# Adding a scan's residual by transfers into a DRAM copy, with the bound and the eviction taken by ScalarE

### Which function is being tuned?

```
xn = _layernorm(x, axis=-1)
x = x + L0_attn(xn, ...) + L0_ffn(xn, ...)      # the scan stage of the kernel
xn = _layernorm(x, axis=-1)
x = x + L1_attn(xn, ...) + L1_ffn(xn, ...)

# L0_attn
xp = einsum('bsd,pd->bsp', x, W_xproj)
delta = softplus(einsum('bsr,dr->bsd', xp[..., :64], W_dt) + b_dt)
h = h * exp(delta * A) + x_t * delta * B         # over s, for 16 states n
y_t = sum_n h * C
return y + x * D
# L0_ffn: xn times a real and an imaginary matrix, plus bias
```

### What was edited?

x is copied to x2_scr by four DRAM-to-DRAM transfers at the start of the scan. The bound `min(z + b, 88)` becomes `88 - relu(88 - b - z)`: ACT does the relu from PSUM (at n = 10), and its next Exp undoes the sign. ACT also copies the turned sums from PSUM to xp_s (at n = 6), and Pool issues, at n = 8, a transfer with an adding operation into x2_scr. SP loads the first 8 tiles of the next stage during the second half of the scan.

```diff
 def scan_sync(P, sp):
     for n in range(16):
         c_load(P, sp, 0, n)
-    for u in range(8):
-        x2_piece(P, sp, u)
+    x2_copy(P, sp)
     for n in range(16):
         c_load(P, sp, 1, n)
-        if n == 7:
-            x2_piece(P, sp, 8)
-    ...
-    sp.wait_ge(P.sem("x2_out"), 16 * 16)
+    for i in range(2):
+        sp.wait_ge(P.sem(f"x2_out{i}"), 16 * 4)
+    sp.wait_ge(P.sem("sc_dBx"), 16 * 13)
+    for i in range(8):
+        xc_load(P, sp, i)
+    for i in range(2):
+        sp.wait_ge(P.sem(f"x2_out{i}"), 16 * 8)
...
+def x2_copy(P, sp):
+    for i in range(4):
+        sp.dma_start(out=P.d["x2_scr"][i * 512:(i + 1) * 512, :],
+                     in_=P.d["x"][i * 512:(i + 1) * 512, :]).then_inc(P.sem("x2_base"), 16)
+
+def x2_store(P, pool, u):
     hf, dc = u // 8, u % 8
+    pool.wait_ge(P.sem("sc_x2"), u + 1)
+    if u == 0:
+        pool.wait_ge(P.sem("x2_base"), 64)
+    pool.dma_start(out=P.d["x2_scr"][hf * HF:(hf + 1) * HF, dc * 128:(dc + 1) * 128].rearrange("(j p) m -> p j m", p=128),
+                   in_=slot(P.t["xp_s"], u % 2, HF).rearrange("p (j m) -> p j m", j=8),
+                   accum_op=Alu.add).then_inc(P.sem(f"x2_out{u % 2}"), 16)
...
+def scan_pre(P, act, u):
+    ...
+    act.activation(P.t["dz_s"][:], P.bank(6, 2), Act.Relu, bias=P.t["w_b88"][:, dc:dc + 1],
+                   scale=-1.0).then_inc(P.sem("dt_pre"), 1)
+    act.drain()
 def scan_delta(P, act, u):
-    act.wait_ge(P.sem("dt_pre"), u + 1)
-    act.activation(P.t["dz_s"][:], P.t["dz_s"][:], Act.Exp)
+    act.activation(P.t["dz_s"][:], P.t["dz_s"][:], Act.Exp, bias=P.t["w_b88"][:, 8:9], scale=-1.0)
...
+        if n == 6 and u >= 1:
+            scan_x2(P, act, u - 1)
+        if n == 10 and u < 15:
+            scan_pre(P, act, u + 1)
...
+def scan_x2(P, act, u):
+    act.wait_ge(P.sem("sc_zt"), u + 1)
+    if u >= 2:
+        act.wait_ge(P.sem(f"x2_out{u % 2}"), 16 * (u // 2))
+    act.copy(slot(P.t["xp_s"], u % 2, HF), P.bank(6, 2)).then_inc(P.sem("sc_x2"), 1)
...
-def scan_pre(P, dve, u):
-    ...
-    dve.tensor_scalar(P.t["dz_s"][:], P.bank(6, 2), P.t["w_bdt"][:, dc:dc + 1], 88.0,
-                      Alu.add, Alu.min).then_inc(P.sem("dt_pre"), 1)
-def scan_x2(P, dve, u):
-    ...
-    dve.tensor_tensor(xp, xp, P.bank(6, 2), Alu.add).then_inc(P.sem("sc_x2"), 1)
...
 def scan_gpsimd(P, pool):
...
+        if n == 8 and u >= 1:
+            x2_store(P, pool, u - 1)
+    x2_store(P, pool, 15)
 def lnc_sync(P, sp):
-    for i in range(NT):
-        if i >= 8:
-            sp.wait_ge(P.sem("lnc_normed"), i - 7)
...
+    for i in range(8, NT):
+        sp.wait_ge(P.sem("lnc_normed"), i - 7)
+        xc_load(P, sp, i)
```

More of the change, by code:

```diff
@@ L129 @@
     ("c_ls", 128, 4, F32, 11680), ("rp_sc", 128, 4, F32, 11712), ("bn6", 128, 24, F32, 11776),
-    ("nmr", 128, 16, F32, 11872), ("mh", 64, 8, F32, 11936), ("dneg", 64, 64, BF16, 11968),
+    ("nmr", 128, 16, F32, 11872), ("mh", 64, 8, F32, 11936), ("dneg", 64, 64, BF16, 11968), ("w_b88", 128, 9, F32, 12096),
     ("xnT", 128, 8 * T, BF16, 12 * K), ("xpb", 96, T, BF16, 84 * K),
@@ L476, in c_load, with xc_load @@
                  ).then_inc(P.sem(f"bc_in{n}"), 16)
[L479 to L483, removed]
-    hf, dc = u // 8, u % 8
[L485 to L494, removed]
+def xc_load(P, sp, i):
+    sp.dma_start(out=slot(P.t["xc"], i % 8, DM),
+                 in_=P.d["x2_scr"][i * 128:(i + 1) * 128, :]).then_inc(P.sem(f"xc_in{i % 8}"), 16)
+def x2_copy(P, sp):
[3 more added lines that the diff above has]
+def x2_store(P, pool, u):
+    hf, dc = u // 8, u % 8
+    pool.wait_ge(P.sem("sc_x2"), u + 1)
[4 more added lines that the diff above has]
+                   accum_op=Alu.add).then_inc(P.sem(f"x2_out{u % 2}"), 16)
 def scan_dt(P, pe, u):
@@ L592, in scan_tensor @@
     scan_turn(P, pe, 15)
+def scan_pre(P, act, u):
+    dc = u % 8
+    if u == 0:
+        act.wait_ge(P.sem("b88_in"), 1)
+    act.wait_ge(P.sem("dt_mm"), u + 1)
+    if u >= 2:
+        act.wait_ge(P.sem("sc_zt"), u - 1)
+    act.activation(P.t["dz_s"][:], P.bank(6, 2), Act.Relu, bias=P.t["w_b88"][:, dc:dc + 1],
+                   scale=-1.0).then_inc(P.sem("dt_pre"), 1)
+    act.drain()
 def scan_delta(P, act, u):
-    act.wait_ge(P.sem("dt_pre"), u + 1)
-    act.activation(P.t["dz_s"][:], P.t["dz_s"][:], Act.Exp)
+    act.activation(P.t["dz_s"][:], P.t["dz_s"][:], Act.Exp, bias=P.t["w_b88"][:, 8:9], scale=-1.0)
     act.drain()
@@ L613, in scan_scalar @@
     t = P.t
+    scan_pre(P, act, 0)
     scan_delta(P, act, 0)
@@ L632, in scan_scalar @@
             diag_tile(P, act, 1, s).then_inc(P.sem("diag1_done"), 1)
+    scan_x2(P, act, 15)
+def scan_x2(P, act, u):
+    act.wait_ge(P.sem("sc_zt"), u + 1)
+    if u >= 2:
+        act.wait_ge(P.sem(f"x2_out{u % 2}"), 16 * (u // 2))
+    act.copy(slot(P.t["xp_s"], u % 2, HF), P.bank(6, 2)).then_inc(P.sem("sc_x2"), 1)
 def scan_carry(P, act, s):
@@ L665, in scan_z @@
                              P.t["w_dcol"][:, dc:dc + 1], P.bank(4, 2), Alu.mult, Alu.add).then_inc(P.sem("sc_z"), 1)
-def scan_x2(P, dve, u):
-    dve.wait_ge(P.sem("sc_zt"), u + 1)
-    dve.wait_ge(P.sem(f"xp_in{u % 2}"), 16 * (u // 2 + 1))
-    xp = slot(P.t["xp_s"], u % 2, HF)
-    dve.tensor_tensor(xp, xp, P.bank(6, 2), Alu.add).then_inc(P.sem("sc_x2"), 1)
 def scan_vector(P, dve):
     t = P.t
-    scan_pre(P, dve, 0)
+    dve.memset(t["w_b88"][:, 8:9], 88.0)
+    dve.tensor_scalar(t["w_b88"][:, 0:8], t["w_bdt"][:], -1.0, 88.0, Alu.mult, Alu.add).then_inc(P.sem("b88_in"), 1)
     scan_u(P, dve, 0)
@@ L683, in scan_vector @@
             scan_z(P, dve, u - 1)
[L684 to L687, removed]
         if n == 12 and u < 15:
@@ L700, in scan_vector @@
     scan_z(P, dve, 15)
-    scan_x2(P, dve, 15)
 def scan_gpsimd(P, pool):
@@ L857, in lnc_sync @@
 def lnc_sync(P, sp):
-    for i in range(NT):
-        if i >= 8:
-            sp.wait_ge(P.sem("lnc_normed"), i - 7)
-        sp.dma_start(out=slot(P.t["xc"], i % 8, DM),
-                     in_=P.d["x2_scr"][i * 128:(i + 1) * 128, :]).then_inc(P.sem(f"xc_in{i % 8}"), 16)
+    for i in range(8, NT):
+        sp.wait_ge(P.sem("lnc_normed"), i - 7)
+        xc_load(P, sp, i)
     call_load(P, sp, 0)
```

### What did one profiled run look like?

One profiled execution on the slowest core, in us unless ns is written; L12 is line 12 of the kernel. 1 busy time (PEld: TensorE's weight loads), 2 busy tenths in 40 slices (PEclk: granted clock), 3 DMA queues, 4 the chain that ended last, 5 costly groups with the idle time before them and its releaser, 6 DMA issues.

```text
span 2219.3 us, 31277 instructions; the slowest of 8 cores (2194.0 to 2219.3 us)
## 1 busy us (share of the span) xinstructions
PE 1606.3 (72%) x9379; PEld 724.2 (33%) x9379; DVE 1695.4 (76%) x1554; ACT 1088.1 (49%) x1638; POOL 1175.2 (53%) x561
## 2 busy tenths in 40 slices
PE   1215766766666762787879887887759899958999
PEld 1113333433333332333332222222214344443444
DVE  6877999999999996599978878898826888860111
ACT  2536666665455442445438789999922333320000
POOL 5166888888888881244455545655513555540000
PEclk8657787787897885889995778889859999988999
DMA  5415110122100108678543333433349333226542
GB/s 154 141 50 95 29 30 20 29 64 61 34 25 20 39 10 204 128 162 184 137 114 94 97 89 110 114 97 103 107 95 192 80 78 78 58 57 158 146 131 93
DMA packets 251509, 205.67 MB, mean 93 GB/s; under 512 B 158289, under 2 KB 206994, under 8 KB 251218
## 3 DMA queue, kind: packets, MB, share of 16 engines
q1 hardware_dynamic: 229570, 193.81, 33.7%
q0 software_dynamic: 20912, 8.72, 3.6%
q10 hardware_dynamic: 864, 1.15, 0.2%
HBM read 112.68 MB, written 58.26 MB: 77 GB/s over the span
## 4 chain that ended last, share of the span: by engine, by line
PE 31%; DVE 22%; issue 11%; ACT 10%; DVEq 9%; DMA 5%; POOL 4%; SPq 4%; POOLq 2%; ACTq 1%
DVE h_s L697 12%; PE ps L1468 7%; PE ps L1380 6%; ACT prob L1260 4%; PE ps L1168 3%; DVEq L738 3%; PE ps L1189 3%; PE ps L1472 3%; POOL hc_s L711 3%; DVEq L766 3%; ACT dA_s L627 2%; DMA swp<-raw 2%; PE ps L1192 2%; DVEq L1048 2%; POOLq L208 2%
## 5 line engine op out<-in xcount | busy, mean ns | idle before, releaser
L711 POOL TENSOR_TENSOR hc_s<-h_s,C_b 128x1024 bf16<-128x1024 f32 x256 | 549.6, 2147 | 115.4 <-DVE h_s L697 89.4
L1260 ACT ACTIVATE prob<-ps,shf_s 128x512 bf16<-128x512 f32 (+3 forms) x640 | 351.7, 656 | 41.8 <-PE ps L1172 28.0
L627 ACT ACTIVATE dA_s<-delta_b,w_acol 128x1024 bf16<-128x1024 bf16 x256 | 291.3, 1141 | 136.1 <-DVE h_s L697 135.0
L786 POOL TENSOR_TENSOR q_w<-q_r,q_ns 128x1024 bf16<-128x1024 f32 (+1 forms) x132 | 247.6, 1876 | 184.6 <-DVE q_r L769 167.9
L535 PE MATMUL ps<-diag,uT_s 128*128 128x128 bf16 x2048 | 187.9, 246 | 209.6 <-DVE h_s L697 207.4
L750 POOL TENSOR_TENSOR q_v<-q_v,q_rs 128x1024 f32<-128x1024 f32 (+1 forms) x84 | 201.7, 2402 | 245.6 <-DVE q_rs L742 245.5
L697 DVE TENSOR_TENSOR_SCAN h_s<-dA_s,carry,ps 128x1024 f32<-128x1024 bf16 x128 | 289.7, 2325 | 8.2 <-PE ps L535 7.9
L697 DVE TENSOR_TENSOR_SCAN h_s<-dA_s,ps 128x1024 f32<-128x1024 bf16 x128 | 282.8, 2264 | 16.0 <-PE ps L535 14.6
L535 PEld LDWEIGHTS ps<-diag,uT_s 128*128 128x128 bf16 x2048 | 147.8, 111 | 336.2 <-issue 333.4
L769 DVE SCALAR_TENSOR_TENSOR q_r<-q_sq,q_v 128x1024 f32<-128x1024 f32 (+1 forms) x84 | 187.2, 2229 | 12.6 <-issue 1.0
L1380 PE MATMUL ps<-wg_b,xqT 128*128 128x512 bf16 (+1 forms) x768 | 170.7, 366 | 30.4 <-DMA xqT<-xq_scr 18.3
(11 more groups left out here) (139 smaller groups left out, 2419.7 us busy)
## 6 DMA issues: line engine op xcount, KB each, us to landing
q_v<-w_gate SPq DMA_DIRECT2D x22, 512.0 KB, 4.0
q_v<-w_up SPq DMA_DIRECT2D x22, 512.0 KB, 4.0
hq_scr<-q_w SPq DMA_DIRECT2D x40, 256.0 KB, 2.2
xa<-x SPq DMA_DIRECT2D x16, 512.0 KB, 9.9
C_b<-c_scr SPq DMA_DIRECT2D x32, 256.0 KB, 6.5
xp_s<-x SPq DMA_DIRECT2D x16, 512.0 KB, 4.8
x_scr<-xp_s SPq DMA_DIRECT2D x16, 512.0 KB, 3.2
xc<-x_scr SPq DMA_DIRECT2D x16, 512.0 KB, 10.6
```

The source lines that it names most:

```text
L627: act.activation(slot(t["dA_s"], s % 3, HF), slot(t["delta_b"], u % 2, HF), Act.Exp, scale=t["w_acol"][:, dc * 16 + n:dc * 16 + n + 1]).th ...
L711: pool.tensor_tensor(slot(P.t["hc_s"], s % 5, HF), slot(P.t["h_s"], s % 3, HF), slot(P.t["C_b"], n, HF), Alu.mult).then_inc(P.sem("sc_hc"), 1)
L786: pool.tensor_tensor(blocks(slot(P.t["q_w"], k % 3, 1024)[:, 0:w], w), blocks(slot(P.t["q_r"], k % 2, 1024)[:, 0:w], w), ns, Alu.mult).the ...
L1260: act.activation(slot(P.t["prob"], (2 * V + hh) % 8, 512)[:, lo:512], P.bank(2 * (V % 2) + hh)[:, lo:512], Act.Exp, bias=P.t["shf_s"][:, c ...
```

### How fast was the old version?

| what | us |
|---|---|
| time, median of 3 runs | 2224.16 (2223.71 to 2229.65) |
| the profiled execution's own time | 2220.8 |
| its span, slowest core (core 3) | 2219.3 |
| busy in the span: PE / DVE / ACT / Pool | 1606.3 / 1695.4 / 1088.1 / 1175.2 |
| busy between 210 and 500 us (scan): PE / DVE / ACT / Pool | 200.88 / 278.65 / 191.77 / 243.72 of 290 |
| granted clock of TensorE, 210 to 500 us | 0.80 |

### What did the forecast say?

The prediction took DVE to set the scan's pace, its scans of 2.3 us running nearly back to back. 2224 us, less 19 for the bound, plus 4 for the ends, gave 2209 us, between 2192 and 2225.

### What happened to the run time?

New time over old: 1.0145, so slower.

The changed kernel took 2257.07 us (median of 4 runs, 2252.11 to 2265.84) and the kernel before 2226.9 us beside it; the ratio is 1.0145, with a 95% interval of 1.01 to 1.0189. The median of 2226.9 us counts one run of 2309.53 us in which the cores of one die ran at a lower clock; ratios, and the times of the table further down, leave such runs out.

What follows compares the result with a forecast made beforehand.

Steps and rivals of the forecast that it cites:

- Pool's 15 issues would be swallowed by its idle time: In the scan's blocks, on Pool: the 15 added transfer issues were to fit into Pool's idle time, at no cost.
- The bound's move to ACT: Scan, DVE: taking off the bound (1.258 us, 15 times, 18.9 us) was to gain about 19 us; PE not late there.
- Moving the addition off DVE: Scan, DVE: taking off the addition (1.195 us, 16 times, 19.1 us) gains nothing; DVE waits 1.2 us longer for PE.
- this copy fits into the wait for PE: Scan, ACT: about 2.4 us more work per block, with its copy fitting into DVE's wait for PE.
- both ends of the scan: Scan's ends: first addition waits for the copy of x, last adding transfer slower than plain store's 3.2 us; 4 us together.
- The rival that was named: Scan: 512 KB adding transfers take 55 us, ACT waits about 20 us in 14 blocks, near 2485 us; slower side 0.11.

### Why was the prediction wrong?

**The main cause.** The kernel became 1.45% slower because Pool's issue of the adding transfer, at step n = 8 of a block, put Pool late and left its next products overlapping, and DVE's `scan_u` (u = delta times x, at n = 12) had to stand until Pool's run of products was through: 4.07 to 4.29 us in 13 blocks against 0.72 to 0.79 us before, 44 us in all. With the issue at n = 12 instead, `scan_u` took 0.76 us on average, the scan 627.5 to 630.9 us in place of 676.8 to 682.2 (some 5 us of that are a wait for the copy of x, told below), and the kernel was 1.4% faster than the untouched one before beside it, or 1.0% faster (0.9864 / 0.9964 = 0.990) than one with the same plain loads in the last stages, which explain the rest. Nothing else about the change has to go for it to pay. But it then pays no more than the bound's move alone (0.9864 and 0.9843 of the untouched kernel, with intervals that overlap).

**The step that failed** is the sentence that Pool's 15 issues would be swallowed by its idle time. Pool did have the idle time (119.5 us ahead of its products in the changed kernel). But the prediction asked only whether a later product delays the scans that wait for it by a semaphore. It didn't ask what else on DVE meets Pool without one, and so put at nothing what measured 44 us. `scan_u` reads both its inputs from SBUF, and ended 0.54 to 0.56 us after the last of Pool's earlier products in each of three kernels: it took 0.73 us where a product reached 0.18 us into it, as before, 1.84 to 2.04 us with a plain 1.47 us Pool product at n = 8 in the issue's place, and 4.1 us and more with the 1.57 us issue there. Where it met no product it took 0.67 us. DVE's scans and `scan_z`, whose second large input lies in PSUM, are not lengthened: with the issue at n = 12, the 63 scans beside overlapping products took 2.29 us on average, as did the other 193. The hint stood in the kernel before: 0.73 us in the trace, 0.18 us of which overlapped a Pool product.

The Trainium skill, in its page "SBUF — State Buffer", section "Who interferes with whom", says that a DVE instruction with two SBUF inputs contends with a GpSimd instruction that reads SBUF, that the ports which the two engines share are an exclusive lock, and that the order of issue decides who blocks. This case's traces agree for the plain product (one product waited for), and the other way round: the product that began just before the end of `scan_u` took 2.42 us in the kernel before, against 2.13 us for most others. Behind the issue they show more than those sentences: a whole run of products waited for, two in 13 blocks and three in one block of another core, which overlap by about 0.7 us.

**Why more than one.** Behind an issue the products take 2.77 us each and start every 2.1 us, so that one is always under way. That DVE finds no gap for this reason fits every start and end, but was not shown: a drain behind the issue, meant to part them, held Pool for the whole transfer (7.0 us). It did show that the transfer itself is not what blocks, since `scan_u` took 0.67 us while it was under way. Nor is lateness enough: the plain product put Pool 1.4 us late, the issue 0.9 us. The Trainium skill's "GPSIMD Engine Reference", section "Instruction dispatch", says that consecutive Pool instructions are no barrier between Pool's cores, each of which goes on when its own share is done; no row here shows single cores, but the overlap would look like this.

**The terms that were right.** The bound's move to ACT, forecast at 19 us, was worth about 21 us: with it alone the scan took 627.2 to 631.1 us against 647.6 to 652.0. Moving the addition off DVE, forecast at nothing because PE is late there, was worth nothing: the whole change with the issue at n = 12 has the same scan, 627.5 to 630.9 us, and DVE's idle time ahead of its scans rose from 17.8 to 34.6 us. The reason given holds in 11 of 15 blocks, where the scan at n = 6 began on PE's last matmul. In the other four, ACT's new copy held it: it made the decay dA late, and DVE waited 0.84 to 0.95 us for it. So the prediction that this copy fits into the wait for PE was right for the most part, and the scan's length shows no cost of it.

**The term that was mis-sized.** For both ends of the scan 4 us were put down. The last adding transfer cost nothing that can be seen (15.5 to 17.8 us from the last scan to the next stage's first work before, 16.2 to 17.7 after). The first one, which waits for the whole copy of x, held Pool for 13.1 us and DVE for 12.3 us, once (8.5 to 12.3 us of DVE on seven of the eight cores); the copy took 48.3 us to land. It is the smaller part of the loss. With the issue four steps later it was 0.6 us.

**The rival that was named** (adding transfers at 55 us per piece) didn't come: they landed in 7.7 us (median). Its price doesn't follow either: ACT asks for a slot again 30 steps after its issue, about 77 us at some 41 us a block, so a 55 us transfer would hold it only if transfers queued behind one another.

**The sum, on the slowest core of each.** From before to after its scan grew by 685.5 - 652.1 = 33.4 us. `scan_u` gives +44.2, the wait for the copy +12.3, the bound -18.9, the addition -19.1, and idle time ahead of the scans +10.4 (without the copy's wait 29.7 + 17.2 - 12.3 = 34.6 after, 16.0 + 8.2 = 24.2 before): +28.9. The other 4.5 us are not assigned; lengths of neighbouring instructions overlap by about 0.1 us, so such sums are no closer.

### What carries over to other kernels?

Before work is put on Pool, list what DVE runs within the next few steps with both inputs in SBUF: such an instruction can wait for Pool without any semaphore between them, and its length, not an idle time, grows in the profile (here from 0.73 to 4.1 us). If Pool has to issue a transfer, place the issue right behind that instruction, and where Pool can catch up before the next one; here four steps' difference was worth 2.4%. A busy time that rises in an instruction the change doesn't touch is the first thing to look for when a result surprises.

### What did the runs show that was not expected?

- Pool's products overlap behind a transfer's issue (2.77 us each, every 2.1 us), in nearly every block until Pool next ran empty, and don't overlap behind a plain product (2.13 us each).
- A drain on Pool behind an issue waited about as long as the transfer took to land: the next product started 7.0 us after the issue, where the transfers landed in 6.6 us (median).
- The adding issue took 1.57 us of Pool for 512 KB; the four plain wqk issues of 256 KB took 0.91 us each in the profile of before.
- The copy of x inside DRAM took 48.3 us to land, and the 16 loads of C issued ahead of it 13.5 us each in their median (160 to 330 us); over the whole scan before, the 32 loads had a median of 6.5 us.
